# Eight-core two-layer recurrent/attention kernel: P transposed by DMA, first tiles queued at once, roots on GpSimd, layer 1 evictions of 1024 columns

**Trace summary.** How to read it: one execution, slowest core, us unless ns; L and a number is a source line. 1 busy time by engine, 2 the same in 40 slices (tenths; PEclk the granted TensorE clock), 3 DMA queues, 4 the chain that set the end, 5 groups by cost and what they waited for, 6 DMA issues and landing times.

```text
span 1215.2 us, 16316 instructions; the slowest of 8 cores (1208.4 to 1215.2 us)
## 1 busy us (share of the span) xinstructions
PE 1174.2 (97%) x5704; PEld 542.9 (45%) x5704; DVE 585.9 (48%) x804; ACT 323.2 (27%) x440; POOL 120.9 (10%) x220
## 2 busy tenths in 40 slices
PE   4799999999999999999999998999999999999998
PEld 2344444444444444444444443444444444444444
DVE  3354221366564775226556874021244455556666
ACT  3423311333333111123344634533111001101110
POOL 1021111011111111111102221110000000000000
PEclk9899999999999999999999999999999999999999
DMA  7595954555564684545545997542000002222234
GB/s 193 162 150 78 197 90 76 91 103 114 100 114 64 131 165 73 84 78 109 107 89 82 166 172 136 89 94 78 1 1 1 1 22 88 63 68 87 81 87 149
DMA packets 57104, 116.49 MB, mean 96 GB/s; under 512 B 6720, under 2 KB 15168, under 8 KB 57024
## 3 DMA queue, kind: packets, MB, share of 16 engines
q0 software_dynamic: 31104, 65.03, 34.5%
q1 hardware_dynamic: 25920, 50.43, 13.9%
HBM read 159.47 MB, written 20.97 MB: 148 GB/s over the span
## 4 chain that ended last, share of the span: by engine, by line
PE 93%; DVE 3%; ACT 2%; issue 1%; DMA 1%; DVEq 0%; SPq 0%; ACTq 0%
PE PS L150 91%; PE PS L800 1%; DMA S<-xtok 1%; PE PS L278 0%; ACT S L643 0%; DVE S L154 0%; ACT S L640 0%; DVE BN L244 0%; ACT S L267 0%; DVE CB L784 0%; DVE BN L245 0%; ACT S L288 0%; ACT S L490 0%; ACT L253 0%; DVE S L269 0%
## 5 line engine op out<-in xcount | busy, mean ns | idle before, releaser
L150 PE MATMUL PS<-S 128*128 128x512 bf16 x5264 | 1147.7, 380 | 15.9 <-DVE S L537 4.3
L150 PEld LDWEIGHTS PS<-S 128*128 128x128 bf16 x5264 | 514.4, 98 | 633.2 <-issue 31.4
L154 DVE TENSOR_TENSOR S<-S,PS 128x512 bf16<-128x512 bf16 x96 | 66.0, 688 | 191.4 <-PE PS L150 175.0
L336 ACT ACTIVATE S<-PS 128x512 bf16<-128x512 f32 x96 | 57.3, 597 | 231.4 <-PE PS L150 228.9
L788 ACT ACTIVATE S<-PS,CB 128x2048 bf16<-128x2048 f32 x16 | 31.5, 1968 | 244.5 <-DVE CB L786 244.4
L154 DVE TENSOR_TENSOR S<-S 128x512 f32<-128x512 f32 (+2 forms) x60 | 62.9, 1048 | 7.8 <-ACT S L490 1.4
L784 DVE TENSOR_REDUCE CB<-PS 128x1 f32<-128x1024 f32 x32 | 39.2, 1224 | 52.2 <-PE PS L827 33.5
L678 DVE SCALAR_TENSOR_TENSOR S<-S,PS 128x512 f32<-128x512 f32 x32 | 22.0, 688 | 83.4 <-ACT S L669 83.0
L127 POOL DMA_DIRECT2D S<-wg x48 | 27.3, 568 | 298.1 <-PE PS L150 249.6
L726 DVE CAST S<-PS 128x512 bf16<-128x512 f32 x32 | 22.1, 691 | 57.4 <-PE PS L150 57.1
L420 DVE TENSOR_SCALAR S<-S 128x512 f32<-128x512 f32 x32 | 13.7, 427 | 61.8 <-ACT S L415 61.4
(11 more groups left out here) (77 smaller groups left out, 544.4 us busy)
## 6 DMA issues: line engine op xcount, KB each, us to landing
S<-wg POOLq DMA_DIRECT2D x48, 256.0 KB, 5.1
S<-wu POOLq DMA_DIRECT2D x48, 256.0 KB, 6.0
S<-wd POOLq DMA_DIRECT2D x16, 768.0 KB, 8.0
S<-xtok SPq DMA_DIRECT2D x16, 512.0 KB, 6.0
S<-xt SPq DMA_DIRECT2D x16, 512.0 KB, 14.5
x1s<-S SPq DMA_DIRECT2D x16, 512.0 KB, 3.2
S<-x1s SPq DMA_DIRECT2D x32, 256.0 KB, 4.0
out<-S SPq DMA_DIRECT2D x31, 256.0 KB, 2.5
```

Of the source, the lines that this page charges most:

```text
L150: ins = te.matmul(dst, l, r, start=(i == 0), stop=(i == n - 1))
L154: return DVE.did(ve.tensor_mul(o, a, b))
L336: at = ACT.did(se.activation(sil, ps(bg), AF.Silu, scale=1.0 / 127.0))
```

**Starting point.**

| what | value |
|---|---|
| median of 3 runs | 1216.22 us (lowest 1213.27) |
| profiled execution, its own time | 1216.2 us |
| span of its slowest core | 1215.2 us (cores: 1208.4 to 1215.2) |
| granted clock, mean by core | 0.993 to 0.996 |
| TensorE busy | 1174.2 us, 97% of the span |
| VectorE / ScalarE / GpSimd busy | 585.9 / 323.2 / 120.9 us |
| chain that ended last | TensorE 93%, VectorE 3%, ScalarE 2% |
| matmuls of line 150, 128x512 | 5264, mean 380 ns each (overlapping), busy 1147.7 us |
| transposes of line 278 (layer 0) | 128, busy 10.8 us |
| activation table loads, line 401 | 14, mean 1283 ns |
| TensorE wait for VectorE, line 537 (mix of layer 1) | 4.3 us, once |
| TensorE wait for ScalarE, line 643 (Square) | 2.0 us, once |
| first token tile in SBUF (chain) | from 1.97 us, for 7.21 us |
| TensorE waits at line 278 for VectorE / ScalarE | 11.6 / 10.3 us |
| DMA queues | GpSimd's 65.03 MB, the other's 50.43 MB |

**Task.**

```python
xn = layernorm(x)                                  # layer 0
z  = sigmoid(xn @ Wz.T + bz);  ht = xn @ Wh.T + bh
s  = scan(h_t = (1 - z + 1e-8) * h_{t-1} + z * ht)
g  = silu(down(silu(xn @ wg.T) * (xn @ wu.T)))     # hidden 3072, int weights / 127
x  = x + s * g
xn = layernorm(x)                                  # layer 1
q, k, v = split(xn @ W_qkv.T)
s  = softmax(q @ k.T / 32) @ v
xr, xk = mu_r*xn + (1-mu_r)*prev, mu_k*xn + (1-mu_k)*prev
g  = silu(sigmoid(xr @ Wr.T) * (relu(xk @ Wk.T)**2 @ Wv.T))
x  = x + s * g
```

**Patch.** The P transpose leaves TensorE, PSUM and VectorE for one `dma_start_transpose` of 128x2048 bf16 for each tile, on SyncE's queue; the score loop holds three units back instead of one, and the ring of PSUM banks in it has four banks instead of two. Token tiles 8 to 15 of layer 0 are transposed by DMA as well. The first eight token tiles are queued at once, the first weights in pairs between the statistics; rstd is an add and a power of -0.5 on GpSimd (before: Ln and Exp on ScalarE); the sigmoid of z becomes a tanh. Loads of Wq, Wk and WvT of layer 1 go out one at a time. In layer 1's FFN both 512-token spans of a product are evicted by one instruction, r is computed ahead of v, and the token-shift mix works on 1023 columns with one token for both spans.

```diff
-    POOL, SYN = Line(nc.gpsimd), Line(nc.sync)
+    POOL, SYN = Line(nc.gpsimd, sem("s_pool"), True), Line(nc.sync)
...
+    def dma_t(dst, src, s):
+
+        SYN.eng.dma_start_transpose(dst, src).then_inc(s.h, 16)
         s.n += 16
         return (s, s.n)
...
-        for i in range(1, 4):
-            xk_load(i)
-        POOL.after(xk_tok[1])
-        for _ in range(4):
-            w_load()
-        SYN.after(w_tok[1])
-        for i in range(4, 8):
+        for i in range(1, 8):
...
+            rs, half = [MV[:, o:o + n].rearrange("p (t k) -> p t k", k=1) for o in (32 + i, 56)]
+            POOL.after(ln0_tok[i + n - 1])
+            t = POOL.did(nc.gpsimd.tensor_scalar(rs, var, EPS_LN, None, ALU.add))
+            POOL.after(t)
+            t = POOL.did(nc.gpsimd.tensor_tensor(rs, rs, half, ALU.pow))
...
+        def w_pair():
+            w_load()
+            w_load()
+
         ln0_stats(0)
         ln0_rstd(0)
-        ln0_norm(0)
-        ln0_transpose(0)
-        ln0_stats(1)
-        ln0_rstd(1)
-        ln0_stats(2)
-        ln0_norm(1, True)
-        ln0_rstd(2)
-        ln0_transpose(1)
-        ln0_stats(3)
-        ln0_norm(2, True)
-        ln0_rstd(3)
-        ln0_transpose(2)
+        POOL.after(xk_tok[1])
+        w_pair()
+        for i in range(1, 4):
+            ln0_stats(i)
+            ln0_rstd(i)
+            w_pair()
+            ln0_norm(i - 1, True)
+            ln0_transpose(i - 1)
         ln0_norm(3)
         ln0_transpose(3, True)
-        early0 = [lambda: (ln0_stats(4), ln0_stats(5), ln0_rstd(4, 2)),
-                  lambda: (ln0_norm(4), ln0_norm(5, True), ln0_stats(6), ln0_stats(7)),
-                  lambda: (ln0_rstd(6, 2), ln0_norm(6), ln0_norm(7, True)),
-                  lambda: (ln0_transpose(6), ln0_transpose(7, True))]
+        ln0_stats(4)
+        ln0_rstd(4)
+        ln0_stats(5)
+        ln0_norm(4, True)
+        ln0_rstd(5)
+        early0 = [lambda: (ln0_stats(6), ln0_norm(5, True), ln0_rstd(6)),
+                  lambda: (ln0_stats(7), ln0_norm(6, True), ln0_rstd(7), ln0_transpose(4), ln0_transpose(5)),
+                  lambda: (ln0_norm(7), ln0_transpose(6), ln0_transpose(7, True)),
+                  lambda: None]
+        x_sem = sems("s_xt", 4)
+
+        def ln0_dma(i):
+            SYN.after(ln0_tok[i])
+            dst = chunks(bf(XN + 8192, 8192), 8)[:, :, (i % 8) * 128:(i % 8 + 1) * 128]
+            xn_tok[i] = xnb_free[i % 4] = dma_t(dst, bf(XRK + (i % 4) * 1024, 1024), x_sem[i % 4])
+
         late0 = collections.deque()
         for i in range(8, NT, 4):
             late0.append(lambda i=i: [ln0_stats(q) for q in range(i, i + 4)])
             late0.append(lambda i=i: (ln0_rstd(i, 4), [ln0_norm(q) for q in range(i, i + 4)]))
-            late0.append(lambda: None)
-            late0.append(lambda i=i: [ln0_transpose(q) for q in range(i, i + 2)])
-            late0.append(lambda i=i: [ln0_transpose(q) for q in range(i + 2, i + 4)])
+            late0.append(lambda i=i: [ln0_dma(q) for q in range(i, i + 4)])
...
-                at = ACT.did(se.activation(av[:, c0], ps(b), AF.Sigmoid, scale=-1.0, bias=CB[:, NBZ + e:NBZ + e + 1]))
+                at = ACT.did(se.activation(av[:, c0], ps(b), AF.Tanh, scale=0.5, bias=CB[:, NBZ + e:NBZ + e + 1]))
...
-            def mix(c, part):
-                lo, hi = (1, 512) if part == 0 else (512, 1024)
+            def mix(c):
                 base = XN + h * 8192 + c * 1024
-                x, p = S[:, base + lo:base + hi], S[:, base + lo - 1:base + hi - 1]
-                df = S[:, MD:MD + hi - lo]
+                x, p = S[:, base + 1:base + 1024], S[:, base:base + 1023]
+                df = S[:, MD:MD + 1023]
                 DVE.after(xn1_tok[h, 1], st.get("md"))
                 t = DVE.did(ve.tensor_sub(df, x, p))
                 DVE.after(t)
-                DVE.did(ve.scalar_tensor_tensor(S[:, XR + c * 1024 + lo:XR + c * 1024 + hi], df,
-                                                CB[:, MUR + c:MUR + c + 1], p, ALU.mult, ALU.add))
-                t = DVE.did(ve.scalar_tensor_tensor(S[:, XK + c * 1024 + lo:XK + c * 1024 + hi], df,
-                                                    CB[:, MUK + c:MUK + c + 1], p, ALU.mult, ALU.add))
+                for o, mu in ((XR, MUR), (XK, MUK)):
+                    t = DVE.did(ve.scalar_tensor_tensor(S[:, o + c * 1024 + 1:o + (c + 1) * 1024], df,
+                                                        CB[:, mu + c:mu + c + 1], p, ALU.mult, ALU.add))
                 st["md"] = t
-                xrk_tok[h, part] = t
+                xrk_tok[h] = t
 
             steps.append(edge)
-            for part in range(2):
-                for c in range(0, NC8, 2):
-                    steps.append(lambda c=c, part=part: (mix(c, part), mix(c + 1, part)))
+            for c in range(NC8):
+                steps.append(lambda c=c: mix(c))
...
+        def more_loads():
+
+            nonlocal wvt_tok, fold_tok
+            for c in range(NC8):
+                fold_tok = dma(POOL, bf(WQ + c * 1024, 1024), wqn[c], f_sem)
+                yield
+                fold_tok = dma(POOL, bf(WK + c * 1024, 1024), wkn[c], f_sem)
+                yield
+            POOL.after(xn1_tok[1, 1])
+            for c in range(NC8):
+                wvt_tok = dma(POOL, bf(TMP + c * 1024, 1024), wvt[c], wvt_sem)
+                yield
+
+        def ps2(b):
+            return PS[:, b * 512:(b + 2) * 512]
+
+        def both_spans(k, col):
+
+            bs = []
+            for s in range(2):
+                b = bank()
+                mm = mms(ps(b), [(w_tile(k, c), S[:, col + c * 1024 + s * 512:col + c * 1024 + (s + 1) * 512])
+                                 for c in range(NC8)])
+                bs.append(b)
+            assert bs[1] == bs[0] + 1
+            return bs, mm
+
+        more = more_loads()
         for h in range(2):
             XR, XK = XRH[h], XKH[h]
-            units = [(o, s) for o in range(NC8) for s in range(2)]
-            if h == 1:
-                units[0:8] = [(o, s) for s in range(2) for o in range(4)]
-            for o, s in units:
-                k = wpos + o
-                PE.after(w_tok[k], xrk_tok[h, s])
-                b = bank()
-                mm = mms(ps(b), [(w_tile(k, c), S[:, XK + c * 1024 + s * 512:XK + c * 1024 + (s + 1) * 512])
-                                 for c in range(NC8)])
-                dst = bf(KACT + o * 1024 + s * 512, 512)
-                rt = fp(HS + s * 1024, 512)
-                ACT.after(mm, rk_free[s])
-                at = ACT.did(se.activation(rt, ps(b), AF.Relu))
-                bank_free[b] = at
+            PE.after(xrk_tok[h])
+            for o in range(NC8):
+                PE.after(w_tok[wpos + o])
+                bs, mm = both_spans(wpos + o, XK)
+                rt = fp(HS, 1024)
+                ACT.after(mm, rk_free)
+                at = ACT.did(se.activation(rt, ps2(bs[0]), AF.Relu))
+                for b in bs:
+                    bank_free[b] = at
                 ACT.after(at)
-                rk_free[s] = kact_tok[s] = ACT.did(se.activation(dst, rt, AF.Square))
-                if not s:
-                    continue
-                w_done(k, mm)
-                if h:
-                    continue
-                dma(POOL, bf(WQ + o * 1024, 1024), wqn[o], f_sem)
-                fold_tok = dma(POOL, bf(WK + o * 1024, 1024), wkn[o], f_sem)
-                step(late1, 2 if o == 7 else 1)
+                rk_free = ACT.did(se.activation(bf(KACT + o * 1024, 1024), rt, AF.Square))
+                w_done(wpos + o, mm)
+                if h == 0:
+                    step(late1, 2 if o == 7 else 1)
+                else:
+                    next(more, None)
             wpos += NC8
             for o in range(NC8):
                 k = wpos + 2 * o
                 PE.after(w_tok[k], w_tok[k + 1])
-                bk, vm = [], []
-                for s in range(2):
-                    PE.after(kact_tok[s])
-                    b = bank()
-                    vm.append(mms(ps(b), [(w_tile(k, c), S[:, KACT + c * 1024 + s * 512:KACT + c * 1024 + (s + 1) * 512])
-                                          for c in range(NC8)]))
-                    bk.append(b)
-                rtok = []
-                for s in range(2):
-                    b = bank()
-                    mm = mms(ps(b), [(w_tile(k + 1, c), S[:, XR + c * 1024 + s * 512:XR + c * 1024 + (s + 1) * 512])
-                                     for c in range(NC8)])
-                    ACT.after(mm, r_free[s])
-                    rtok.append(ACT.did(se.activation(fp(RS + s * 1024, 512), ps(b), AF.Tanh, scale=0.5)))
-                    bank_free[b] = rtok[s]
+                br, mm = both_spans(k + 1, XR)
+                ACT.after(mm, r_free)
+                at = ACT.did(se.activation(fp(RS, 1024), ps2(br[0]), AF.Tanh, scale=0.5))
+                for b in br:
+                    bank_free[b] = at
```

(103 more changed lines are left out.)

**Effect.** Change in run time: -0.3%.

Both kernels were timed in 20 runs each. The median went from 1216.78 us to 1214.54 us, and the ratio of the two is 0.997 with a 95% interval of 0.9956 to 0.9984: a gain of 3.6 us where 31 had been forecast. Some executions of both kernels ran with one die or both at a lower clock; they are left out of the ratio and of all comparisons here.

A forecast was written before the change was run, and what follows sets the result against it. The prediction took TensorE to bound the kernel almost everywhere (97% busy, 93% of the chain). Its terms summed as 17 + 3 + 4 + 6 + 1 = 31 us, so 1216 - 31 = 1185 us, range 1175 to 1206.

The forecast's parts named there:

- that danger: Attention loop: at 20 us per transposing DMA the queue outruns the tile period, giving about 1233 us; slower had chance 0.11.
- 17 us for the P transposes: Attention loop: 16 transposes in 1.06 us for each of 16 tiles leave TensorE for DMA queues, 17 us gained.
- 3 us at the end: Last scores to first P V: evictions, reciprocal and copies now covered by P V units, about 3 us gained.
- 6 us at the start: Kernel start: TensorE idles 16.8, 3.5 and 6.5 us; roots off ScalarE and early-queued tiles gain 6 us.
- The idle stretches: Kernel start: TensorE idle for 16.8, 3.5 and 6.5 us, the third at clock 0.74.
- first tile still lands at about 9 us: Kernel start: early-queued tiles compete with the first weights, and the first tile's landing stays at about 9 us.
- 4 us for the 64 transposes: Layer 0's second half: 64 transposes dropped from TensorE at 66 ns each, about 4 us gained.
- 1 us gained in layer 1: Layer 1: longer wait for the whole mix, against a Square wait put behind the r projection; 1 us net gain.
- some 5: Layer 1: the whole mix must be ready at once, so the 4.3 us wait becomes some 5 us.
- the 2.0 us wait that went: Layer 1: the 2.0 us wait on Square goes behind the r projection.

**Why the prediction was wrong.**

31 us were forecast and 3.6 us came. The main cause: transposing tiles 8 to 15 of layer 0 by DMA, forecast as 4 us gained, lost some 9 us. With that part alone put into the kernel before, it became 10 us slower (ratio 1.0083); with that part alone taken out of the change, the ratio went from 0.997 to 0.9899, nearly 9 us faster. That is 13 us of the 27 that are missing; the rest is in the list below.

The 64 transposes are off TensorE, as forecast. But the 256 KB transposes run in the same stretch as a dense stream of weight loads, and on most cores a median one took 14 to 26 us to land instead of the 5.6 to 7.6 us seen on the others. VectorE, in program order, waited until the transposes of the first four tiles gave their buffers back (20.9 us on one struck core), and TensorE behind it for 12.8 us, with half clock after. With four more buffers that wait went and some 8 us came back. TensorE then waited up to 7.6 us for weights instead, whose loads took 19.5 us where they had taken 5.3. A different set of cores is struck each time, and the slowest counts.

That is the step that failed: "Layer 0's second half drops 64 transposes, at the same 66 ns about 4 us" counted what leaves TensorE, and not the four buffers that wait for the landing nor the loads beside it. The prediction did say that no row shows what a transposing DMA takes. It put that danger in the attention loop only, at 20 us each: the right price in the wrong place. In the attention loop the 512 KB transposes landed in a median of about 5 us, far below the 17 us period of a tile. In layer 0 the slow landing came true, and no term looked at what waits there.

The Trainium skill ("Advanced Engine Details and Errata", section "X-Bar Transpose (TRN2)") says that "TRN2 transpose DMAs are as fast as regular DMAs". The traces here do not bear it out: a plain 512 KB store of x1 landed in a median of 2.6 us, a 512 KB transpose of P in about 5 us in the attention loop. No run compares the two between the same places, so this is a sign and not a proof.

The other terms, on a core that layer 0 left alone (15.1 us gained in all):

- 17 us for the P transposes: mis-sized. The work is gone, yet first exp to end gained 11.6 us on this core, the term at the end included. Putting the transposes back on TensorE, one unit behind, took about 13 us by the times (9 to 17) and 9 to 12 us by the traces. Some 4.5 us of the difference are waits that the transposes had covered: three of 1.12 us for the eviction of y and two of 0.56 us for exp. Issuing the y products ahead of the held back units removed the first kind and 3.8 us between first and last exp, 3 us by the end of the kernel.
- 3 us at the end: misread. The chain of waits names one thing at a time; it showed evictions and copies on VectorE ahead of the last quarter's P V, and the prediction took TensorE to be idle meanwhile. The timeline shows it running the unit held back, idle for 0.20 us. From last exp to end the change gained 1 us once the two added units are taken off, about the 1.06 us of one tile's transposes, which the 17 us already hold. The new kernel even has a wait there in some executions: up to 2.4 us for the last P transpose, and 3.4 us at half clock, in the kernel with the tiles back on TensorE.
- 6 us at the start: about 4 us. With the tiles back on TensorE the first z eviction came at 209.2 to 211.0 us by core, before the change at 213.6 to 214.5 us. The idle stretches did not close at their root. Normalising and evicting the first tiles now both run on ScalarE, 1.25 and 1.03 us in turn, and the first tile's normalisation stands behind the second tile's statistics: on this core its transposes start at 11.4 us against 8.7 us before, and the first large matmul at 21.7 us against 21.3 us. The prediction's "first tile still lands at about 9 us" was the second tile; the statistics of the first began at 4.7 us on the core whose chain was read. What the roots, the order of loads and the tanh bring each was not run alone.
- 4 us for the 64 transposes: right where nothing is struck, 8.8 us together with the start on this core.
- 1 us gained in layer 1: wrong sign, it was 5.8 us lost. The forecast wait of "some 5" us measured 5.2 us, but on every core, and the core compared had none before. With it came 6.8 us at the lower clock level, of which 1.9 us fell into the wait and the rest lost 2.5 us; the 2.0 us wait that went was forecast rightly. Taking the mix one unit earlier, in the kernel with the tiles back on TensorE, removed both and made it 8 to 11 us faster.

What stays open is why some cores are struck and others not in the same execution, and why the weights and the transposes are slow together. Over 20 us with the same weight loads issued, the DMA engines' busy share was 1.32 on a struck core while they moved 101 GB/s, and 0.95 at 155 GB/s on a free one. That the weight loads are what slows the transposes is not shown: on the free core the same loads ran beside them. No run separated the packets' size from their number, or moved the transposes to a stretch without loads.

**What to carry to other kernels.**

When work moves from a compute engine to DMA, look at who waits for its landing and for its source buffer, in program order, and at the other traffic of that stretch; price it by the slow landing, not the quiet one. Work that looks removable may be covering a wait: list what follows it on the same engine, and what must be ready then. A chain of waits does not show that an engine outside it was idle; ask the timeline before a wait is counted as gain.

**What the runs showed of the hardware.**

- A DMA transpose of 128x2048 bf16 (512 KB) from SBUF to SBUF landed in a median of 4.8 to 5.6 us by core in the attention loop. One of 128x1024 (256 KB) among weight loads landed in 3.3 to 8.6 us on one core and in up to 31.2 us on another, in the kernel with eight buffers.
- The issue of one on SyncE's queue took from 1.2 to 15.2 us, and what stood behind it in that queue waited: on one core of the changed kernel the eight issues in layer 0 ended at 128.8 us, and the next loads of x went out from 128.9 us.
- The 24 transposes raised the packets under 512 B from 6,720 to 48,192 for 10.5 MB, so about 250 bytes each (worked out, if no other part of the change added such packets).
- An add and a power of -0.5 on 128 values took GpSimd 0.23 and 0.58 us. With the roots off ScalarE, its five table loads of 1.28 us between 25 and 48 us (core 6) were gone.
- Removing one wait of TensorE of 5.2 us gave 8 to 11 us; 6.8 us at the lower clock went with it, of which 5 us had been beside work.
- Thirty table loads of ScalarE, 1283 ns each, gone from the z and h part of layer 0 saved nothing there: the first and the last z eviction were 434.5 us apart in both kernels, and ScalarE had been idle for 86.3 us before 14 of them, waiting for TensorE.
